# First layer of a four-layer kernel: recurrence sums turned two pairs later, output projection behind the feed-forward, final gate one tile later

## The edit

Four things move, and nothing is added or taken away. On PE, `out(i-1)` goes from ahead of `ffn(i)` to behind it. On ACT, `out(i-1)` goes from ahead of `ffn(i)` to behind `lift(i+1)`. On DVE, `turn_out(i-1)` goes from after pair 2 to after pair 4. On POOL, `gate` goes from after the query of pair 6 to after that of pair 2, and is then that of tile `i-2` instead of `i-1`; the gate of tile 14 comes behind the loop. The slots of `ring` that `ffn` uses and the counts that PE waits for follow from the new order.

```diff
         def up_slot(a, n):
-            return (a + n) % 2
+            return (max(0, a - 1) + n) % 2
...
             def project(a):
                 for n, name in enumerate(("Wq", "Wk", "Wv", "Wbeta")):
                     if n >= 2 or a in (1, 2):
                         pe.wait_ge(evacuated, a * 4 + n - 1)
-                    elif a >= 3:
-                        pe.wait_ge(relu_ready, (a - 3) * M + n + 3)
+                    elif a == 3:
+                        pe.wait_ge(relu_ready, n + 3)
+                    elif a and n == 0:
+                        pe.wait_ge(relu_ready, (a - 2) * M)
+                    elif a:
+                        pe.wait_ge(s_ready, a - 3)
...
             def out(a):
                 pe.wait_ge(o_turned, a + 1)
-                if a + 3 < NT:
-                    pe.wait_ge(evacuated, (a + 3) * 4 + 3)
+                if a + 1 < NT:
+                    pe.wait_ge(relu_ready, (a + 1) * M + 3)
                 else:
-                    pe.wait_ge(relu_ready, a * M + 3)
+                    pe.wait_ge(relu_ready, NT * M)
...
             def ffn(a):
...
-                        elif a and n == 1:
-                            pe.wait_ge(s_ready, a)
                         elif a + 2 < NT:
-                            pe.wait_ge(evacuated, (a + 2) * 4 + (4 if a or n else 3))
+                            pe.wait_ge(evacuated, (a + 2) * 4 + 3 + n)
+                        elif n == 0:
+                            pe.wait_ge(relu_ready, a * M)
                         else:
-                            pe.wait_ge(relu_ready, a * M)
+                            pe.wait_ge(s_ready, a - 1)
...
                 if i:
                     sum_terms(i - 1, 1)
+                ffn(i)
+                if i:
                     out(i - 1)
-                ffn(i)
                 sum_terms(i, 0)
...
-                if i:
-                    out(i - 1)
                 ffn(i)
                 if i + 1 < NT:
                     lift(i + 1)
+                if i:
+                    out(i - 1)
...
-                    if p == 6 and i:
-                        gate(i - 1)
+                    if p == 2 and i >= 2:
+                        gate(i - 2)
+            gate(NT - 2)
             gate(NT - 1)
...
-                    if p == 2 and i:
+                    if p == 4 and i:
                         turn_out(i - 1)
```

## The program it belongs to

```
xn = layernorm(x)
# mixer: gated delta rule
q, k, v = xn @ Wq + bq, xn @ Wk + bk, xn @ Wv + bv
k    = k / (norm(k) + 1e-6)                 # for each head
beta = sigmoid(xn @ Wbeta + bbeta)
for each step t:                            # a state of 8x8 for each head
    delta = v_t - S k_t
    S     = S + beta_t * outer(delta, k_t)
    o_t   = S q_t
s = o @ Wo + bo
# feed-forward, ternary weights
h = bitlinear(xn, w_fc) + gate * (xn @ v.T @ fast_b.T @ u.T)
g = bitlinear(relu(h) ** 2, w_proj)
x = x + s * silu(g)
```

## Baseline

| what | value |
|---|---|
| three runs of the kernel before | 4993.38, 5002.67, 5003.23 us, median 5002.67 |
| profiled execution: its own time | 5000.8 us |
| profiled execution: its span in the trace | 4999.2 us |
| span of the first layer's tiles | about 60 to 600 us |
| mean granted TensorE clock | 0.922 of 2.4 GHz |

### Profiler output for the unedited kernel

How to read it: one execution, slowest core, us unless ns; L and a number is a source line. 1 busy time by engine, 2 the same in 40 slices (tenths; PEclk the granted TensorE clock), 3 DMA queues, 4 the chain that set the end, 5 groups by cost and what they waited for, 6 DMA issues and landing times. The chain is left out here.

```text
span 4999.2 us, 47475 instructions
## 1 busy us (share of the span) xinstructions
PE 4049.3 (81%) x13671; PEld 1859.4 (37%) x13734; DVE 3591.4 (72%) x5224; ACT 2516.3 (50%) x3881; POOL 2876.1 (58%) x2181
## 2 busy tenths in 40 slices
PE   7888875999649978878887799898978777777776
PEld 2333332764216643333332454453423222222222
DVE  7888775125547669999998544445543899999998
ACT  4343341334438766666664344445355555555554
POOL 3566457017254459999994311014430788889887
PEclk8999888999879989999999899899989999999998
DMA  1110111212211134444441433221100434444342
GB/s 50 42 42 9 66 47 48 69 56 81 96 55 57 43 127 153 155 158 153 153 157 65 93 43 45 38 38 43 62 13 34 136 133 137 138 139 133 135 140 98
DMA packets 161701, 434.82 MB, mean 87 GB/s; under 512 B 28150, under 2 KB 51384, under 8 KB 160048
## 3 DMA queue, kind: packets, MB, share of 16 engines
q1 hardware_dynamic: 142512, 374.41, 24.4%
q0 software_dynamic: 18944, 57.57, 3.3%
HBM read 363.67 MB, written 68.68 MB: 86 GB/s over the span
## 5 line engine op out<-in xcount | busy, mean ns | idle before, releaser
L1670 ACT ACTIVATE mb_h<-m_dt,m_a_neg 128x512 f32<-128x512 f32 x1024 | 665.0, 681 | 724.8 <-DVE r L1825 332.2
L1529 PE MATMUL mb_y<-r,m_diag_y 128*128 128x512 f32 x1024 | 549.3, 671 | 272.7 <-POOL r L1750 160.5
L1816 DVE TENSOR_TENSOR_SCAN mb_h<-mb_h,m_u 128x1024 f32<-128x1024 f32 x320 | 733.9, 2294 | 10.8 <-DVE mb_h L1805 0.5
L1773 POOL TENSOR_TENSOR m_u<-m_bsb,m_xs 128x1024 f32<-128x1024 f32 x256 | 600.4, 2369 | 175.7 <-DMA m_bsb<-bc_rows 175.7
L1773 POOL TENSOR_TENSOR m_u<-m_bsb,m_dtx 128x1024 f32<-128x1024 f32 x256 | 596.2, 2358 | 50.9 <-DVE m_dtx L1857 28.9
L1529 PE MATMUL mb_y<-m_hc,w_common 128*128 128x512 f32 x1024 | 496.8, 624 | 151.4 <-DVE m_hc L1825 87.2
L1816 DVE TENSOR_TENSOR_SCAN m_hs<-mb_h,m_u 128x1024 f32<-128x1024 f32 x192 | 437.4, 2278 | 1.7 <-POOL m_u L1773 1.7
L1529 PEld LDWEIGHTS mb_y<-r,m_diag_y 128*128 128x128 f32 x1024 | 195.8, 207 | 620.1 <-POOL r L1750 237.8
L2299 DVE TENSOR_REDUCE at_mx<-at_ps_s 128x4 f32<-128x512 f32 (+1 forms) x256 | 242.9, 957 | 234.6 <-PE at_ps_s L2113 234.2
L1750 POOL TENSOR_TENSOR r<-m_hs,m_csb 128x1024 f32<-128x1024 f32 x128 | 304.9, 2382 | 120.8 <-DVE m_hs L1816 119.7
L1529 PEld LDWEIGHTS mb_y<-m_hc,w_common 128*128 128x128 f32 x1024 | 190.4, 196 | 449.5 <-issue 192.4
(11 more groups left out here) (518 smaller groups left out, 8580.4 us busy)
## 6 DMA issues: line engine op xcount, KB each, us to landing
m_bsb<-bc_rows SPq DMA_DIRECT2D x256, 512.0 KB, 4.9
m_csb<-bc_rows SPq DMA_DIRECT2D x256, 512.0 KB, 3.9
at_q<-q_parts SPq DMA_DIRECT2D x144, 128.0 KB
x_slots<-d_zeros SPq DMA_DIRECT2D x8, 1024.0 KB, 5.1
kept_x<-r SPq DMA_DIRECT2D x2, 4096.0 KB, 14.0
xg_xg<-x_slots SPq DMA_DIRECT2D x32, 256.0 KB, 2.6
y_slots<-xg_yo POOLq DMA_DIRECT2D x32, 256.0 KB, 2.3
xl_xg<-x_slots SPq DMA_DIRECT2D x32, 256.0 KB, 2.6
```

The lines of the kernel that those rows point to most:

```text
L1529: mm = nc.tensor.matmul(ps_y[:, h], weight, hc[:, q % RING, s], start=False, stop=g == GROUPS - 1 and s == SG - 1)
L1670: ins = nc.scalar.activation(ps_h[:, q % 2, s], dt[:, i % 2, h], ACT.Exp, scale=a_neg[:, n:n + 1])
L1773: nc.gpsimd.tensor_tensor(u[:, q % RING], bsb[:, n % RING], dtx[:, i % 2, h].unsqueeze(1).broadcast_to([P, SG, TILE]), ALU.mult).then_inc( ...
L1816: V.tensor_tensor_scan(flat(to), flat(ps_h[:, q % 2]), flat(u[:, q % RING]), 0.0, ALU.mult, ALU.add).then_inc(h_ready, 1)
```

## On the chip

Run time went down by 1.4%.

The changed kernel takes 4926.58 us (median of four runs, 4926.10 to 4936.79) against 5001.45 us (four runs, 4993.38 to 5003.23; one more than in the table ahead of the prediction): a ratio of 0.9858, with a 95% interval of 0.9841 to 0.9875. Two further sets of runs of both kernels gave 0.9867 (0.9851 to 0.9884) and 0.9878 (0.9860 to 0.9896). Between the medians of each set lie 74.9, 64.3 and 61.6 us. The profiled execution took 4936.79 us, with a span of 4935.1.

What follows compares the result with a forecast made beforehand. DVE's recurrence plus its wait for PE's sums was taken as the bound; -64.2 - 1.4 - 0.8 + 0.6 = -65.8 us from the profiled 5000.8 gives 4935.0, by the median 4937, own range 4926 to 4946, widened up to 4954.

Steps and rivals of the forecast that it cites:

- DVE's wait for the sums goes, 64.2 + 1.4 us: DVE's `turn_out` no longer waits for PE's sums: gain 64.2 us in tiles 1 to 13, 1.4 in tile 15.
- The cover of 3.0 for two pairs: DVE reaches `turn_out` at 15.5 us after the turn; PE's sums are there at 12.46, so nothing is waited.
- The key norms are late next, 0.6 in one tile: DVE's `inverse` behind pair 2 waits for ACT's square root where PE is slow: 0.6 us, taken once, for tile 1.
- PE isn't the bound, by 2.0, and keeps its clock: PE's order takes 26.44 us a tile, leaving 2.0 idle before the third projection; that shorter gap keeps the full clock.
- Rival 1: PE's clock still falls in each tile: 7 us lost at least (4944), 27 at most (4964); chance 0.15.
- POOL, ACT: no cost: POOL's moved `gate` and ACT's later `lift` and `out` keep their covers, so they cost DVE and PE 0.
- rival 2: The chain POOL `correct`, ACT `lift`, ACT `out`, PE's second projection becomes the bound: 4950 to 4976 us; chance 0.05.
- The end, 0.8: At the layer's end the last query no longer waits behind POOL's `gate` of tile 14: gain 0.8 us.

Runs made afterwards that it cites:

- e_turn_p2: Changed kernel with DVE's part alone undone, the turned sums after pair 2 again: 5002.4 us, ratio 1.0019 to the kernel before.
- e_turn_alone: Kernel before with DVE's part alone, the turned sums after pair 4 instead of pair 2: 4986.09 us, ratio 0.9981.
- e_turn_p3: Changed kernel with the turned sums after pair 3 instead of pair 4, single execution: 467.81 us from first turn to last turned sums.
- e_gate_p6: Changed kernel with POOL's part alone undone, the gate of tile i-1 after the query of pair 6 again: ratio 0.9865.

## Review

### Why the prediction was right, and where a step was off

The forecast was 4937 us, the sum 4935.0 on the profiled execution. That execution took 4936.8. The median, 4926.58, came out 10 us below the forecast, only 0.6 above the lower end of its own range, 4926. Below the forecast it lies by luck: the two medians are 74.9 apart where the forecast had 65.7, while in no traced execution did the layer gain more than 64.0, less than the 65.8 of the sum. The rest can only lie outside the layer, where the profiled executions differ by over 20 us; in the two later sets, with medians 64.3 and 61.6 apart, it is not there. One slip in the working: without the 0.6 of tile 1 the waits can give 66.4, not 66.6.

- *DVE's wait for the sums goes, 64.2 + 1.4 us.* Right. The 15 waits became the one at the end, and e_turn_p2 shows that without this place of the turned sums nothing of it is left (that the place alone is not enough, e_turn_alone shows). The cover of 3.0 for two pairs is right as well: one pair (e_turn_p3) leaves waits of up to 1.1.
- *The key norms are late next, 0.6 in one tile.* This is the term that was mis-sized, on both sides of the product. The wait was found where it was looked for, but a tile with a late root costs 1.29 us, since DVE's addition then meets POOL's query; and there were three such tiles in the profiled execution (seven in another), not one. That is 3.9 us instead of 0.6, and in the second execution 9.0. The step that failed took the wait at its row of the kernel before, tile 1, in which POOL stood still when the addition ran, because DVE had waited: the wait for the sums hid not only the lateness of the root, but also the neighbour. The trace of before does show the neighbour, but in tiles 0 and 14, whose rows the prediction didn't read. Two small things go the other way: an undisturbed tile is 28.38, not 28.45 (0.9 in 13 tiles), and tile 14 no longer has its held-up addition. 61.0 in tiles 1 to 13 and 2.9 behind them make the 63.9 measured, against 65.8.
- *PE isn't the bound, by 2.0, and keeps its clock.* Right in the main: the idle is 2.12, the clock 0.96. But the clock still fell in single tiles (tile 11: its third and fourth projection took 3.29), and this is what makes the roots late. Rival 1 was therefore partly true, in 2 to 6 of the 12 tiles behind tile 1, at 1.3 us each and not 0.6 or 2.1. The prediction went by tile 7, at full clock after an idle of 3.08. In these 12 tiles of the three executions PE's idle before the third projection was 2.09 to 2.28 in 22 cases, and 14 of them had slow projections, 10 slow enough to make the root late; it was 1.26 to 1.77 in the other 14 cases, and none of them was slow. The shorter idle comes where the slow tile before put PE further back than DVE; in the second execution that is so behind every slow tile, by 0.4, and so slow tiles and tiles at full clock take turns there. What decides between the 14 and the 8 of about equal idle stays open. The Trainium skill's rule on repeated short idles (page "TensorE: Matmul & The Clock Gate", section "A second HAM failure mode: psum-queue depth-cycling"), which the prediction names, fits the 14 and doesn't fit the 8.
- *POOL, ACT: no cost.* Right. `lift` came at 22.5 (22.4 worked out), the output's copy at 23.1 (23.0), no one waited for either. e_turn_alone shows that this chain, rival 2, is real: with the feed-forward late, DVE waits 2.7 a tile for `lift`.
- *The end, 0.8.* Right: 9.88 became 9.08, and e_gate_p6 brings it back.

### What to carry to other kernels

When a wait is taken away, whatever the waiting engine did right behind it moves next to other neighbours: look not only for what is late next, but also for what the other engines do at that moment. Where they stood still as well, the trace of before can't show it; look then at the iterations without the wait, here tiles 0 and 14. Two moves that are each worth little (a gain of 7 and a loss of 3.5 us here) can be worth 64 together, if each one alone only hands the wait to the other engine; so a change of order is judged, and tried, as a whole. And where runs of a long kernel differ by 10 us, a length between two fixed instructions in the trace tells small changes apart that the whole time can't; but it needs several traces, since here it repeated to 0.02 us in one kernel and moved by 4.7 in another.

### What the runs showed of the hardware that I had not expected

- An addition of 64 columns on DVE, 0.19 us long, took up to 1.30 us when it began 0.02 to 0.03 us behind a POOL instruction of 1.27, with operand and result in SBUF; with the result in PSUM, 0.23. The reciprocal of the same 64 columns, also from SBUF to SBUF, kept its 0.55 beside the same instruction.
- A power of 128x64 numbers on POOL took 10.6 us, more than eight times as long as a product of 128x512.
- In three executions of an unchanged program PE's third and fourth projection were slow (2.41 us and more instead of 1.98) after 14 of 22 idles of 2.09 to 2.28 us, and after none of 14 idles of 1.26 to 1.77. They were slow in all tiles of e_turn_p2 behind 5.78, and at full clock in two tiles of the kernel before behind 3.03 and 3.08.
